# Four graph layers over one 8192 x 8192 matrix: some degree sums move to TensorE, tiles are loaded in twos, a copy changes its engine

### What does this kernel compute?

```python
a = adj + eye(n); deg = a.sum(axis=1)                      # layer 0
dinv = where(deg > 0, deg ** -0.5, 0)
x = layernorm(x + (dinv[:, None] * a * dinv[None, :]) @ x @ W0)
Ax = adj @ x                                               # layer 1
x = layernorm(x + (1 - 0.1 * x - 0.01 * sum(x * Ax, axis=1, keepdims=True)))
h = relu((adj + eye(n)) @ x @ W2.T + b2)                   # layer 2
x = layernorm(x + h / (norm(h, axis=1, keepdims=True) + 1e-7))
# layer 3: A is adj without its diagonal; products of its signs with x, an attention of
# two values per row, att * A @ (x @ Wg), and two gated (GRU) cells for each node
x = layernorm(x + diag(adj)[:, None] * (edge_cell + node_cell))
```

### What was edited?

- The blocks second and third in rows 0 to 3, and second in row 4 (9 blocks, 36 tiles), are left out of VectorE's adds. TensorE multiplies them with a 128 x 32 matrix of ones into a PSUM bank; in each of these rows ScalarE copies that bank to SBUF, and four more matmuls turn it and add it to the degrees that VectorE's sum gave.
- In sweep 1 two neighbouring tiles are loaded by one transfer into two neighbouring slots, where both slots became free at least five tiles earlier; both share one semaphore. In HBM two tiles now lie side by side: each partition's run is 16 KB for a pair, and the loads of one tile take 8 KB of it.
- The accumulator's slot is 18 instead of 13, and ScalarE's copy of the counts comes one tile later in a row.
- In sweep 5, VectorE copies the turned inputs of the cells from PSUM instead of ScalarE, in two halves; those of the last cell stay on ScalarE.

```diff
+def summed_by_pe(v):
+    return v.sweep == 1 and v.row <= 4 and v.n % ROWS in (1, 2) and v.kind == "scan1" and v.col > v.row
...
+            if t - 1 in together:
+                s = slot[t - 1] + 1
+                signal[t], fill[t] = signal[t - 1], fill[t - 1]
+            else:
+                may = [s for s, at in free_from.items() if at <= t and until[t] <= limit.get(s, until[t])]
+                two = [s for s in may if s % 2 == 0 and s + 1 in may and v.sweep == 1 and q % 2 == 0 and t
+                       and max(free_from[s], free_from[s + 1]) <= max(t - PAIR_AHEAD, -1) and until[t + 1] <= limit.get(s + 1, until[t + 1])]
+                if two:
+                    together.add(t)
...
+                    if t in TOGETHER:
+                        free(t + 1)
+                        sp.dma_start(ring[:, s:s + 2, :, :].rearrange("p s k i -> p (s k i)"), adj[at // 2])\
                             .then_inc(loaded[s], 16)
+                    elif vis.half is None:
+                        sp.dma_start(ring[:, s, :, :], adj_tile(at)).then_inc(loaded[s], 16)
...
+            def degree_sums(src, first):
+                for half in range(2):
+                    for kk in range(KK):
+                        c = (2 * half + kk) * CQ
+                        last = nc.tensor.matmul(deg_sums[c:c + CQ, :], ones_32[:, :], src[:, kk, half * HALF:half * HALF + HALF],
+                                                start=first, stop=False, skip_group_check=True, tile_position=(0, c))
+                return last
+
+            def turn_degrees():
+                for t in range(G // 2):
+                    last = nc.tensor.matmul(turned_deg.rearrange("p (h t) -> p t h", h=2)[:, t, :], cnt_sb[:, t * P:t * P + P],
+                                            fold_count[:, :], start=False, stop=True, skip_group_check=True)
                 return last
...
+                        if summed_by_pe(vis):
+                            arrived(t)
+                            degree_sums(ring[:, SLOT[t], :, :], (k, q) == (1, 0)).then_inc(pe_used, 1)
...
-                        if r and (k, q) == (0, 1):
-                            copy_counts(r - 1)
                         if r and (k, q) == (0, 2):
                             root()
+                            copy_counts(r - 1)
+                        if r in PE_DEGREES and (k, q) == (4, 0):
+                            copy_degrees(r)
...
-                        else:
+                        elif not summed_by_pe(vis):
                             tt(acc, acc, mine, ALU.add).then_inc(dve_added, 1)
...
+            def keep_inputs(u):
+                p, g0, g1 = CELLS[u]
+                wait(et_made, u + 1)
+                step(V.tensor_copy, ET[:, 0:G // 2, :].rearrange("p g c -> p (g c)"), mid[:, 0:HALF]).then_inc(et_copied, 1)
+                if u == LAST_BUT_ONE or g1 == G:
+                    step(V.tensor_copy, ET[:, G // 2:G, :].rearrange("p g c -> p (g c)"), mid[:, HALF:SB])\
+                        .then_inc(et_copied, 1)
```

More of the change, by code:

```diff
@@ L33 @@
 SLOTS = 19
-ACC_SLOT = 13
+ACC_SLOT = 18
 LATE_SLOT = 14
@@ L39 @@
 KEPT_FROM = 4
+PAIR_AHEAD = 5
 Visit = namedtuple("Visit", "n sweep row col kind layer half")
@@ L175, in number_tiles @@
     slot, fill, pe_no, act_no, sign_no, dve_no, fix_no, scan_no = {}, {}, {}, {}, {}, {}, {}, {}
+    signal, together = {}, set()
     row_tiles = ROWS * Q
@@ L188, in number_tiles @@
         if v.n == FIRST_OF[2]:
-            free_from = {s: at for s, at in free_from.items() if s < ACC_SLOT or s > PT_SLOT + 1}
+            free_from = {s: at for s, at in free_from.items() if s < LATE_SLOT or s > PT_SLOT + 1}
             free_from[ACC_SLOT] = v.n * Q
@@ L201, in number_tiles @@
                      LATE_SLOT: ROWS * row_tiles, LATE_SLOT + 1: ROWS * row_tiles}
-            s = min((s for s, at in free_from.items() if at <= t and until[t] <= limit.get(s, until[t])),
-                    key=lambda s: (free_from[s], s))
+            if t - 1 in together:
[7 more added lines that the diff above has]
+                    together.add(t)
+                s = min(two, key=lambda s: (max(free_from[s], free_from[s + 1]), s)) if two \
+                    else min(may, key=lambda s: (free_from[s], s))
+                fills[s] += 1 if v.half is None else KK
+                signal[t], fill[t] = s, fills[s]
             slot[t] = s
             free_from[s] = until[t]
-            fills[s] += 1 if v.half is None else KK
-            fill[t] = fills[s]
-            if v.sweep == 1:
+            if v.sweep == 1 and not summed_by_pe(v):
                 dve_no[t] = len(dve_no) + 1
@@ L228, in number_tiles @@
                     used_by_pe(kept_tiles(v.row - 1)[j][0])
+            if summed_by_pe(v):
+                used_by_pe(t)
         if v.n == FIRST_OF[2]:
@@ L232, in number_tiles @@
     assert len(scan_no) == ROWS * ROWS * Q
-    return slot, fill, pe_no, act_no, sign_no, dve_no, fix_no, scan_no
-SLOT, FILL, PE_NO, ACT_NO, SIGN_NO, DVE_NO, FIX_NO, SCAN_NO = number_tiles()
+    return slot, signal, together, fill, pe_no, act_no, sign_no, dve_no, fix_no, scan_no
+SLOT, SIGNAL, TOGETHER, FILL, PE_NO, ACT_NO, SIGN_NO, DVE_NO, FIX_NO, SCAN_NO = number_tiles()
 def last_tile(n):
@@ L250, in last_in @@
     mine = [t for t in SLOT if t < FIRST_OF[2] * Q and SLOT[t] in slots]
-    return max((PE_NO[t] for t in mine if t in PE_NO), default=0), max(DVE_NO[t] for t in mine)
+    return [max((no[t] for t in mine if t in no), default=0) for no in (PE_NO, ACT_NO, DVE_NO)]
+PE_DEGREES = {v.row: last_tile(v.n) for v in VISITS if summed_by_pe(v)}
+assert sorted(PE_DEGREES) == list(range(len(PE_DEGREES)))
 LEFT_OUT = {(4, 1): (0,), (5, 0): (1,), (6, 0): (2,), (6, 7): (3,), (7, 4): (4,), (7, 5): (5,), (7, 6): (6,)}
@@ L327, in build @@
         ones_8 = sb("ones_8", [P, CQ], F8)
+        ones_32 = sb("ones_32", [P, CQ])
         fold_count = sb("fold_count", [P, 2])
@@ L360, in build @@
         turned_deg = mid[:, 0:G]
+        deg_sums = mid[:, 0:HALF]
         turned_cnt = tail[:, HALF:HALF + G]
@@ L408, in build @@
         own_added = sem("own_added")
+        deg_copied = sem("deg_copied")
         deg_turned = sem("deg_turned")
@@ L467, in tiles, with adj_tile @@
             return slice(row * G, row * G + G)
+        def adj_tile(n):
+            return adj[n // 2][:, n % 2 * KK * SB:n % 2 * KK * SB + KK * SB].rearrange("p (k i) -> p k i", k=KK)
         def a_rows(sweep):
@@ L497, in _, with free @@
             held = {}
+            def free(t):
+                s = SLOT[t]
+                if s in held:
+                    before = held[s]
+                    if before in PE_NO:
+                        wait(pe_used, "pe", PE_NO[before])
+                    if before in ACT_NO:
+                        wait(act_seen, "act", ACT_NO[before])
+                    if before in DVE_NO:
+                        wait(dve_added, "dve", DVE_NO[before])
+                elif s == ACC_SLOT:
+                    wait(folded, "folded", ROWS)
+                held[s] = t
             def load(vis):
@@ L501, in load @@
                     t = vis.n * Q + q
+                    if t - 1 in TOGETHER:
+                        continue
                     s = SLOT[t]
[L503 to L516, removed]
+                    free(t)
+                    at = (vis.row * ROWS + vis.col) * Q + q
+                    if t in TOGETHER:
+                        free(t + 1)
+                        sp.dma_start(ring[:, s:s + 2, :, :].rearrange("p s k i -> p (s k i)"), adj[at // 2])\
                             .then_inc(loaded[s], 16)
+                    elif vis.half is None:
+                        sp.dma_start(ring[:, s, :, :], adj_tile(at)).then_inc(loaded[s], 16)
                     else:
@@ L521, in load @@
                             sp.dma_start(tile_view(ring[:, s, :, :], vis)[:, j * KK:j * KK + KK, :],
-                                         adj[at + j].rearrange("p (k i) -> p k i", k=KK)
-                                         [:, :, vis.half * HALF:vis.half * HALF + HALF]).then_inc(loaded[s], 16)
+                                         adj_tile(at + j)[:, :, vis.half * HALF:vis.half * HALF + HALF])\
+                                .then_inc(loaded[s], 16)
             for vis in VISITS[:EXTRA_AFTER + 1]:
@@ L543, in _ @@
                                 sp.wait_ge(neg_used, (n - 1) * Q + q + 1)
-                            sp.dma_start(ring[:, q, :, :], adj[(m * ROWS + (m + j) % ROWS) * Q + q]
-                                         .rearrange("p (k i) -> p k i", k=KK)).then_inc(neg_loaded[q], 16)
+                            sp.dma_start(ring[:, q, :, :], adj_tile((m * ROWS + (m + j) % ROWS) * Q + q))\
+                                .then_inc(neg_loaded[q], 16)
                 sp.wait_ge(neg_used, ROWS * ROWS * Q)
@@ L571, in _ @@
             nc.gpsimd.memset(ones_8[:, :], 1.0)
+            nc.gpsimd.memset(ones_32[:, :], 1.0)
```

(50 more changed lines are left out.)

### Where does the old version spend its time?

The page is one execution under the profiler, slowest core; times in us unless marked ns, Lnnn a source line. Parts: engine busy times, 40 slices in busy tenths (PEclk is TensorE's granted clock), DMA queues, the critical chain, the costliest instruction groups (busy, mean ns, idle before and its releaser), DMA issues.

```text
span 2537.1 us, 24466 instructions
## 1 busy us (share of the span) xinstructions
PE 2315.4 (91%) x8798; PEld 929.6 (37%) x8798; DVE 1089.3 (43%) x1289; ACT 1578.8 (62%) x1200; POOL 238.4 (9%) x253
## 2 busy tenths in 40 slices
PE   2456687899999999999999999999999999999997
PEld 0111122222344443344444434444444434444443
DVE  7899999899631102221111032211201034355454
ACT  7777777777665573966774704444534466656665
POOL 1132123223100000000000031000000020000000
PEclk9967888899999999999999999999999999999999
DMA  9999999999999899999898789776676597887884
GB/s 400 420 421 421 421 420 418 413 417 421 405 421 377 308 364 365 421 421 380 331 331 318 258 348 381 276 254 233 234 258 236 191 344 308 303 311 286 308 303 152
DMA packets 140687, 862.34 MB, mean 340 GB/s; under 512 B 22432, under 2 KB 22592, under 8 KB 40208
## 3 DMA queue, kind: packets, MB, share of 16 engines
q1 hardware_dynamic: 139792, 859.89, 87.3%
q0 software_dynamic: 768, 0.82, 0.1%
HBM read 858.55 MB, written 2.10 MB: 339 GB/s over the span
## 4 chain that ended last, share of the span: by engine, by line
PE 75%; DMA 12%; DVE 8%; ACT 2%; issue 1%; SPq 0%; DVEq 0%; POOL 0%; ACTq 0%; POOLq 0%
PE odd L710 21%; PE even L710 20%; DMA ring<-in_adj_t 12%; PE even L688 8%; DVE ring L1330 7%; PE tail L688 6%; PE mid L688 5%; PE tail L738 4%; PE even L697 2%; ACT signs L1118 2%; PE mid L950 2%; PE odd L738 2%; PE odd L719 1%; PE mid L731 1%; PE mid L946 1%
## 5 line engine op out<-in xcount | busy, mean ns | idle before, releaser
L1118 ACT ACTIVATE signs<-ring 128x2048 fp8e4<-128x2048 f32 x512 | 958.7, 1904 | 363.8 <-PE tail L738 161.9
L1330 DVE TENSOR_TENSOR ring<-ring 128x2048 f32<-128x2048 f32 (+3 forms) x317 | 622.3, 1963 | 50.3 <-DMA ring<-in_adj_t 26.5
L710 PE MATMUL odd<-ring,X 128*128 128x512 f32 x1216 | 526.4, 593 | 0.0
L1129 ACT ACTIVATE signs<-ring 128x2048 f16<-128x2048 f32 x256 | 488.7, 1909 | 19.5 <-issue 1.1
L710 PE MATMUL even<-ring,X 128*128 128x512 f32 x1152 | 498.8, 593 | 0.0
L688 PE MATMUL even<-ring,X 128*64 128x512 f32 x1472 | 351.8, 620 | 0.1
L710 PEld LDWEIGHTS odd<-ring,X 128*128 128x128 f32 x1216 | 230.3, 190 | 286.7 <-issue 284.7
L710 PEld LDWEIGHTS even<-ring,X 128*128 128x128 f32 x1152 | 218.0, 190 | 271.4 <-issue 269.9
L719 PE MATMUL odd<-signs,ones 128*32 128x512 fp8e4 x1024 | 123.2, 479 | 183.2 <-ACT signs L1118 182.8
L1330 DVE TENSOR_TENSOR ring<-odd,ring 64x512 f32<-64x512 f32 (+1 forms) x11 | 7.0, 639 | 500.0 <-PE odd L710 499.8
L688 PE MATMUL mid<-ring,X 128*64 128x512 f32 x896 | 216.0, 617 | 5.2 <-DMA ring<-in_adj_t 2.1
(11 more groups left out here) (183 smaller groups left out, 1237.7 us busy)
## 6 DMA issues: line engine op xcount, KB each, us to landing
ring<-in_adj_t SPq DMA_DIRECT2D x784, 1024.0 KB, 9.3
ring<-in_adj_t SPq DMA_DIRECT2D x64, 512.0 KB, 6.7
x_stage<-in_x SPq DMA_DIRECT2D x8, 256.0 KB, 12.1
out_y<-X SPq DMA_DIRECT2D x7, 256.0 KB, 8.4
out_y<-X SPq DMA_DIRECT2D x2, 128.0 KB, 2.0
x_stage<-in_bhhe POOLq DMA_DIRECT2D x1, 96.0 KB, 6.7
x_stage<-in_bhhn POOLq DMA_DIRECT2D x1, 96.0 KB, 8.4
ring<-in_bihe POOLq DMA_DIRECT2D x1, 64.0 KB, 6.2
```

The source lines that it names most:

```text
L710: last = nc.tensor.matmul(into[:, h * HALF:h * HALF + HALF], X[:, k_tile + kk, :], src[:, kk, h * HALF:h * HALF + HALF], start=first and k ...
L1118: nc.scalar.activation(signs[:, (SIGN_NO[t] - 1) % SIGN_SLOTS, :, :], ring[:, SLOT[t], :, :], ACT.Sign, saturate=False)\
L1129: nc.scalar.activation(scanned[:, n % 2, :, :], ring[:, SLOT[t], :, :], ACT.Relu, scale=-1.0, accum_out=neg_seen[:, n:n + 1]).then_inc(act ...
L1330: return do(*operands, **options)
```

### How long did it take before?

| | before |
|---|---|
| median of 3 runs | 2541.79 us (2539.16 to 2543.83) |
| profiled execution, its span | 2538.84 us, 2537.1 us |
| busy TensorE / VectorE / ScalarE / GpSimd | 2315.4 / 1089.3 / 1578.8 / 238.4 us |
| moved by DMA | 862.34 MB, 340 GB/s over the span |
| chain that ended last | TensorE 75%, DMA 12%, VectorE 8%, ScalarE 2% |

### Faster or slower?

New time over old: 1.0019, so close to no change.

The changed kernel takes 2545.69 us (median of 20 runs, 2543.77 to 2548.86) against 2541.19 us for the kernel before (20 runs beside them). The ratio is 1.0019, with a 95% interval of 1.0013 to 1.0025: slower by 4.5 us, a small difference, but one that is clear of the noise.

What follows compares the result with a forecast made beforehand. The prediction took full DMA to bound sweep 1, VectorE almost as tight and TensorE binding beside DMA in its last stretch; 2541.8 - 5.6 - 1.5 - 2.5 gave 2532.2 us, range 2518 to 2545 us.

Steps and rivals of the forecast that it cites:

- the sums fit on TensorE: Sweep 1, rows 0 to 4: 36 groups of four float32 matmuls at 646 ns fit, with room left in 57.10 of 75 us.
- The forecast's strongest rival: Sweep 1's five changed rows: queue runs dry one tile period each, 12.5 us, giving 2554 us; chance of slower 0.14.
- The step on the rate: Sweep 1's stream: 16 KB pieces instead of 8 KB raise the rate 1% over seven rows, saving 5.6 us.
- fewer holds of the queue: Sweep 1's loads: the DMA queue is held less often, saving perhaps 1.5 us more.
- The reading that VectorE's adds and 43.9 us of idle time fill 640 us: Sweep 1: VectorE almost as tight as DMA, 241 adds of 2.32 us with 43.9 us idle filling 640 us.
- The copies: Sweep 5: eight ScalarE copies of 1.007 us move to a mostly waiting VectorE, counted as 2.5 us gained.
- VectorE's freed time would become idle time: Sweep 1, rows 0 to 4: of about 84 us freed on VectorE, most becomes idle since DMA already runs full.

### Why was the prediction wrong?

Forecast was a gain of 9.6 us to 2532 us, in a range up to 2545 us; measured were 2545.69 us, slower by 4.5 us than the kernel before.

**The main cause of the slowdown is where TensorE's program lands after a jump, for which the forecast had no term.** The changed kernel has 657 more TensorE instructions ahead of a branch that is jumped over. The jump now lands some ten instructions ahead of the end of a 16 KB packet of program, and TensorE, which has stood 2.79 us for the first packet, stands 4.50 us more for the second; the granted clock falls to 0.50 meanwhile. Two runs in which no executed instruction differs show it. With 112 instructions of filling in the jumped branch the changed kernel took 2541.93 instead of 2545.69 us, and its ratio to the kernel before went from 1.0019 to 1.0006, with an interval (0.9998 to 1.0015) that holds 1. With 144 the kernel before took 2545.97 instead of 2540.8 us, with the same break after four matmuls. So the landing costs 3.3 us by the ratios (3.8 us by the medians) in the changed kernel and 5.1 us in the kernel before. The sums in row 4 (below) weigh as much, but what pairs bring pays part of that back. The trace before already showed 2.16 us of "issue" at the jump.

**The step "the sums fit on TensorE" failed in row 4, and it is why no gain was left with the landing put right.** The forecast took the room from an average, 57.10 busy us of 75. But room is needed where the sums stand. The four sums of row 4, 0.9 us each, come among kept products and a block that TensorE multiplies anyway; from 340 to 380 us TensorE was busy for 38.1 of 40 us already before the change. The sums hold slots of the ring (with the landing moved, the DMA queue waits 7.3 us for them), the stream falls from 425 to 354 GB/s, and row 4 takes 83.7 us, instead of 79.9 us with all sums on VectorE. With the landing moved and these four tiles alone back on VectorE the kernel took 2538.77 instead of 2541.93 us, a ratio of 0.9988 instead of 1.0006 (4.6 us). The price of the sums was not the fault: at 646 ns for each of four matmuls they would take 93 us, but the records overlap, and all 36 took 39.6 us of TensorE's time. The forecast's strongest rival, a queue that runs dry where kept products and sums meet, named this mechanism, but with 12.5 us, for want of two free slots, and in all five rows. It happened in row 4 alone, and loads of one tile instead of two, with all else kept, gave 2541.73 us, no change.

**The step on the rate was right in kind and three times too large in its worth.** In the middle of sweep 1 the stream went from 420 to 425 GB/s, 1.2%, where 1% was guessed. Pairs without the sums and the moved copies took 2538.21 us, a ratio of 0.9991 (0.9982 to 1.0000): 2.3 us, where 5.6 and 1.5 us were counted. No run shows the 1.5 us for fewer holds of the queue by itself. Why a stream that is faster by 1.2% gives so little stays open. Two rows bear on it: with pairs VectorE's wait for loads falls only from 26.1 to 22.2 us up to 640 us, and in row 4 the stream falls below the rate before (401 instead of 417 GB/s from 340 to 360 us, with all sums on VectorE). The reading that VectorE's adds and 43.9 us of idle time fill 640 us was also wrong: 559.7 + 43.9 is 603.6 us, and the rest is VectorE's other work.

**The copies were priced by the wrong time.** TensorE's waits for ScalarE's signs in sweep 5 were 5.8 us, and 2.5 us of them were counted. They fell by 1.0 us, but not through the copies: with pairs and all sums on VectorE they are 4.6 us with the copies on VectorE and 4.4 us with them on ScalarE, at the same ratio of 0.9991.

**That VectorE's freed time would become idle time was right.** Its adds went from 559.7 to 478.5 us up to 640 us, and its idle time ahead of them from 43.9 to 125.0 us.

By the ratios the steps are: pairs -2.3 us, moved copies 0, sums in rows 0 to 3 -0.8 us (noise), sums in row 4 +4.6 us, landing +3.3 us, together +4.8 us, each known to some 2 us only. Each is the difference of two neighbours in one chain of runs, so that they add up is no check; only the 5.1 us of the landing in the kernel before stands by itself. Set against the forecast, the largest single error is the worth of the rate (4.8 us too much), then the sums in row 4 (4.6 us), the landing (3.3 us) and the copies (2.5 us).

### What carries over to other kernels?

In these runs a branch that is jumped over had a cost that depended on how many instructions stand ahead of its end (0.0013 and 0.0020 of the time), so two versions of such a program that differ by a few tenths of a per cent should be compared with the landing held fixed, by filling inside the branch that never runs. An "issue" pause in the middle of a group of equal matmuls, with a packet of program between its halves, is the sign; a slow group behind the jump is not, since the eight matmuls that took 2.05 us behind the second pause also took 2.05 us in three runs without one. And work moved to an engine must be held against that engine's busy time at the very tiles it will stand at, since what it delays there is not its own result but the slots that it reads.

### What did the runs show of the hardware that was not expected?

- At a taken jump TensorE stood 2.0 to 2.8 us, and 4.50 to 4.83 us more when it had made only nine or ten instructions behind the landing; the second packet of program started 5.5 to 6.8 us behind the first in all eight traces, whether TensorE waited for it or not.
- With 188 of 256 tiles in pieces of 16 KB the stream ran at 425 GB/s in the middle of sweep 1, with all in pieces of 8 KB at 420. A packet took 613 ns at 16 KB and 309 ns at 8 KB (medians), so doubling pieces of this size saved about 1%.
- A 128 x 512 float32 copy out of PSUM took VectorE 692 ns, and a 128 x 1024 one took ScalarE 1007 ns, so the move in halves made the copying itself longer (11.1 instead of 8.1 us).
